# Routed feed-forward of a decoder: wide sorted rows, residual and norm inside the experts' stream, first product with features on partitions

## What was changed

The sorted rows are 132 elements wide: 128 features, the row's probability and its own row number. The expert's result, times the probability, plus the row, is normalised right in the loop over pairs, and an indirect store puts each row at its place in the output, so the second DRAM buffer and the gather are gone; rows that pad a tile go behind the output. All 40 sorted tiles have a place of their own on chip and are loaded four at a time. The first product has the weights as the stationary operand and the rows as the moving one, so its result has features on partitions and needs no turning; for that ScalarE copies the expert's first weights to a fixed tile, and the bias is picked for each tile ahead of the loop. Loops are unrolled and every wait is on a constant. In the head the rows are loaded without a ring and the transposes run through six banks of PSUM. The diff, cut to its core:

```diff
+    W = 132
+    PM, ID = D, D + 1
+    GROUP = 4
+    XB, HR, RING = 6, 3, 3
     rows_in = x_in.rearrange("b t d -> (b t) d").rearrange("(u j p) d -> u p j d", p=P, j=NT)
-    rows_out = x_out.rearrange("b t d -> (b t) d").rearrange("(u j p) d -> u p j d", p=P, j=NT)
-    x_sorted = nc.dram_tensor("x_sorted", [SLOTS * P, D], F32, kind="Internal").ap()
-    y_sorted = nc.dram_tensor("y_sorted", [SLOTS * P, D], F32, kind="Internal").ap()
-    sorted_in = x_sorted.rearrange("(u j p) d -> u p j d", p=P, j=2)
-    sorted_out = y_sorted.rearrange("(u j p) d -> u p j d", p=P, j=2)
+    x_sorted = nc.dram_tensor("x_sorted", [SLOTS * P, W], F32, kind="Internal").ap()
+    sorted_in = x_sorted.rearrange("(g j p) d -> g p j d", p=P, j=GROUP)
...
+        x = s.sb("x", [P, NTILE, W])
+        xT = [s.sb(f"xT{u}", [P, NT * P]) for u in range(U)]
...
+        b1p = s.sb("b1p", [P, SLOTS, FC, E])
+        b1s = s.sb("b1s", [P, SLOTS, FC])
+        xs = s.sb("xs", [P, SLOTS, W])
+        to = s.sb("to", [P, SLOTS], mybir.dt.uint32)
         xsT = [s.sb(f"xsT{k}", [P, 2 * P]) for k in range(2)]
+        hb = [[s.sb(f"hb{k}{t}", [P, FC, P]) for t in range(2)] for k in range(2)]
+        g = [[s.sb(f"g{k}{t}", [P, FC, P]) for t in range(2)] for k in range(2)]
+        xb = [s.sb(f"xb{k}", [P, 2, D]) for k in range(2)]
+        r = [s.sb(f"r{k}", [P, 2, D]) for k in range(RING)]
...
+        hps = [s.ps(f"hps{t}", [P, FC, P]) for t in range(HR)]
+        yps = [s.ps(f"yps{k}", [P, 512]) for k in range(2)]
+        turned = [xps[0][:], xps[1][:]] + [a[:].rearrange("p c t -> p (c t)") for a in hps] + [yps[0][:]]
+
...
+            for u in range(2, U):
+                sp.dma_start(x[:, u * NT:(u + 1) * NT, 0:D], rows_in[u]).then_inc(x_ld[u], 16)
+            sp.wait_ge(filled, 2)
+            sp.dma_start(x_sorted.rearrange("(n p) d -> p n d", p=P), xs[:]).then_inc(zeroed, 16)
             ahead.load(sp)
             for dst, src in experts:
                 sp.dma_start(dst[:], src).then_inc(f_ld, 16)
+            sp.wait_ge(zeroed, 16)
             sp.wait_ge(scattered, 16 * NTILE)
+            for i in range(SLOTS // GROUP):
+                sp.dma_start(xs[:, i * GROUP:(i + 1) * GROUP, :], sorted_in[i]).then_inc(xs_ld[i], 16)
+            for k in range(RING):
+                sp.wait_ge(x_st[k], 32 * len(range(k, SU, RING)))
 
...
+            for u in range(U + 2):
+                if u < U:
+                    turn(u)
+                if u >= 2:
+                    logits(u - 2)
+
...
+            def turn_sorted(u):
+                pe.wait_ge(xs_ld[2 * u // GROUP], 16)
+                ahead_of(pe, xsT_done, u - 1)
+                for t in range(2):
+                    m = pe.transpose(xps[u % 2][:, t * P:(t + 1) * P], xs[:, 2 * u + t, 0:D], ident[:])
+                m.then_inc(xsT_mm, 1)
+
+            def hidden(u):
+                pe.wait_ge(xsT_done, u + 1)
+                for t in range(2):
+                    n = 2 * u + t
+                    pe.wait_ge(w1t_done, n + 1)
+                    ahead_of(pe, hb_done, n - HR + 1)
+                    for c in range(FC):
+                        m = pe.matmul(hps[n % HR][:, c, :],
+                                      w1t[u % 2][t][:, c * P:(c + 1) * P],
+                                      xsT[u % 2][:, t * P:(t + 1) * P], start=True, stop=True)
+                    m.then_inc(h_mm, 1)
+
+            def outward(u):
+                ex = [pe.value_load(expert[0:1, 2 * u + t:2 * u + t + 1], min_val=0, max_val=E - 1) for t in range(2)]
+                ahead_of(pe, r_done, u - 1)
+                for t in range(2):
+                    pe.wait_ge(g_done, 2 * u + t + 1)
+                    for c in range(FC):
+                        m = pe.matmul(yps[u % 2][:, t * D:(t + 1) * D], g[u % 2][t][:, c, :],
+                                      w2[:, bass.ds(ex[t], 1), c * D:(c + 1) * D].rearrange("p a d -> p (a d)"),
+                                      start=(c == 0), stop=(c == FC - 1))
+                m.then_inc(y_mm, 1)
+            for v in range(SU + 2):
+                if v < SU:
+                    turn_sorted(v)
+                if 1 <= v <= SU:
+                    hidden(v - 1)
+                if v >= 2:
+                    outward(v - 2)
 
...
+            def first_weights(u):
+                ex = [sc.value_load(expert[0:1, 2 * u + t:2 * u + t + 1], min_val=0, max_val=E - 1) for t in range(2)]
+                for t in range(2):
+                    ahead_of(sc, h_mm, 2 * u + t - 3)
+                    A(w1t[u % 2][t][:], w1[:, bass.ds(ex[t], 1), :].rearrange("p a f -> p (a f)"),
+                      ACT.Copy).then_inc(w1t_done, 1)
+
+            first_weights(0)
+
+            def turn_sorted(u):
+                sc.wait_ge(xsT_mm, u + 1)
+                ahead_of(sc, h_mm, 2 * (u - 1))
+                A(xsT[u % 2][:], xps[u % 2][:, 0:2 * P], ACT.Copy).then_inc(xsT_done, 1)
+
+            def hidden(u):
+                for t in range(2):
+                    sc.wait_ge(hb_done, 2 * u + t + 1)
+                    ahead_of(sc, y_mm, u - 1)
+                    A(g[u % 2][t][:], hb[u % 2][t][:], ACT.Gelu_apprx_tanh).then_inc(g_done, 1)
+
+            def normalise(u):
+                k = u % RING
+                sc.wait_ge(shift_done, u + 1)
+                ahead_of(sc, x_st[k], 32 * (u // RING))
+                for t in range(2):
+                    i = A(xo[k][:, t, :], r[k][:, t, :], ACT.Identity, bias=shift[k][:, t:t + 1],
+                          scale=rstd[k][:, t:t + 1])
+                i.then_inc(xo_done, 1)
+            for v in range(SU + 3):
+                if v < SU:
+                    turn_sorted(v)
+                if 1 <= v < SU:
+                    first_weights(v)
+                if v >= 3:
+                    normalise(v - 3)
+                if 1 <= v <= SU:
+                    hidden(v - 1)
 
...
+            dve.wait_ge(exp_done, 1)
+            done("sum", V.tensor_reduce(sm[:], df[:], axis=AX.X, op=ALU.add))
+            for u in range(U):
+                dve.wait_ge(x_ld[u], 16)
+            done("rec", V.reciprocal(x[:, :, PM], sm[:]))
+            done("ids", V.tensor_copy(x[:, :, ID:W], ids[:].unsqueeze(2).broadcast_to([P, NTILE, W - ID])))
+
...
+            done("chosen", V.tensor_tensor(ended[:], expf[:].unsqueeze(2).broadcast_to([P, SLOTS, E]),
+                                           index[:, 0:E].unsqueeze(1).broadcast_to([P, SLOTS, E]), ALU.is_equal))
+            done("b1p", V.tensor_tensor(b1p[:], ended[:].unsqueeze(2).broadcast_to([P, SLOTS, FC, E]),
+                                        b1[:].unsqueeze(1).broadcast_to([P, SLOTS, FC, E]), ALU.mult))
+            done("b1s", V.tensor_reduce(b1s[:], b1p[:], axis=AX.X, op=ALU.add))
+
+            def targets(i):
+                dve.wait_ge(xs_ld[i], 16)
+                V.tensor_copy(to[:, i * GROUP:(i + 1) * GROUP], xs[:, i * GROUP:(i + 1) * GROUP, ID]).then_inc(to_done, 1)
+
+            def hidden(u):
+                for t in range(2):
+                    n = 2 * u + t
+                    dve.wait_ge(h_mm, n + 1)
+                    ahead_of(dve, g_done, n - 3)
+                    V.tensor_tensor(hb[u % 2][t][:], hps[n % HR][:], b1s[:, n, :].unsqueeze(2).broadcast_to([P, FC, P]),
+                                    ALU.add).then_inc(hb_done, 1)
+
+            def residual(u):
+                ex = [dve.value_load(expert[0:1, 2 * u + t:2 * u + t + 1], min_val=0, max_val=E - 1) for t in range(2)]
+                for t in range(2):
+                    n = 2 * u + t
+                    i = V.scalar_tensor_tensor(xb[u % 2][:, t, :], b2[:, bass.ds(ex[t], 1), :].rearrange("p a d -> p (a d)"),
+                                               xs[:, n, PM:PM + 1], xs[:, n, 0:D], ALU.mult, ALU.add)
+                i.then_inc(xb_done, 1)
+
+            def outward(u):
+                k = u % RING
+                dve.wait_ge(y_mm, u + 1)
+                dve.wait_ge(xb_done, u + 1)
+                ahead_of(dve, xo_done, u - RING + 1)
+                for t in range(2):
+                    i = V.scalar_tensor_tensor(r[k][:, t, :], yps[u % 2][:, t * D:(t + 1) * D],
+                                               xs[:, 2 * u + t, PM:PM + 1], xb[u % 2][:, t, :], ALU.mult, ALU.add)
+                i.then_inc(r_done, 1)
+                dve.wait_ge(r_done, u + 1)
+                for t in range(2):
+                    i = V.bn_stats(stats[:, t, :], r[k][:, t, :])
+                i.then_inc(st_own, 1)
+                dve.wait_ge(st_own, 2 * u + 1)
+                for t in range(2):
+                    i = V.bn_aggr(mv[k][:, t, :], stats[:, t, :])
+                i.then_inc(st_own, 1)
+                dve.wait_ge(st_own, 2 * u + 2)
+                V.tensor_scalar_add(mv[k][:, :, 1], mv[k][:, :, 1], EPS).then_inc(var_done, 1)
+
+            def shifted(u):
+                k = u % RING
+                dve.wait_ge(rstd_done, u + 1)
```

(202 more changed lines are left out.)

147 lines of the change are left out of this document (6 added, 141 removed).

## The program it belongs to

```python
def _L0_ffn_ref(x, switch_w, switch_b, w1, b1, w2, b2):
    E, F = (8, 512)
    t = x.reshape(-1, d)
    route_prob = jax.nn.softmax(t @ switch_w + switch_b, axis=-1)
    route_prob_max = jnp.max(route_prob, axis=-1)
    routes = jnp.argmax(route_prob, axis=-1)
    for e in range(n_experts):
        h = jax.nn.gelu(t @ w1[e] + b1[e])
        y = h @ w2[e] + b2[e]
        out = jnp.where((routes == e)[:, None], y, out)
    return (out * route_prob_max[:, None]).reshape(b, s, d)

x = _layernorm(x + _L0_attn_ref(x, ...))
x = _layernorm(x + _L0_xattn_ref(x, ctx_768, ...))
x = _layernorm(x + _L0_ffn_ref(x, ...))      # the stage that changes
x = _layernorm(x + _L1_attn_ref(x, ...))
x = _layernorm(x + _L1_xattn_ref(x, ctx_768, ...))
x = _layernorm(x + _L1_ffn_ref(x, ...))
```

## Where the time went without the edit

| | us |
|---|---|
| time before, median of 3 | 1723.63 (1717.94 to 1725.7) |
| the profiled execution's own time | 1712.86 |
| its span in the profile | 1711.1 |
| TensorE busy | 1248.1 (73%) |
| VectorE busy | 1171.9 (68%) |
| ScalarE busy | 790.5 (46%) |
| GpSimd busy | 843.8 (49%) |
| mean granted clock of TensorE | 0.853 of full speed |

### One profiled run, no edit

One profiled execution on the slowest core, in us unless ns is written; L12 is line 12 of the kernel. 1 busy time (PEld: TensorE's weight loads), 2 busy tenths in 40 slices (PEclk: granted clock), 3 DMA queues, 4 the chain that ended last, 5 costly groups with the idle time before them and its releaser, 6 DMA issues. The chain is left out here.

```text
span 1711.1 us, 24889 instructions
## 1 busy us (share of the span) xinstructions
PE 1248.1 (73%) x7364; PEld 698.3 (41%) x7365; DVE 1171.9 (68%) x2248; ACT 790.5 (46%) x1281; POOL 843.8 (49%) x889
## 2 busy tenths in 40 slices
PE   4789988998974989996548950289999995674333
PEld 1334443344422556664426630145555553442221
DVE  1799999999993368886414444366776762677886
ACT  3778678767840234442123320046666674222322
POOL 1798898998982033433151136376666640220000
PEclk9899999999997899998569985589999998555666
DMA  4121133123203000000721112100000001111111
GB/s 141 47 99 63 61 100 106 45 74 104 87 21 75 0 15 27 23 24 20 262 98 45 48 40 64 46 11 11 17 17 14 8 8 31 31 37 50 37 45 35
DMA packets 87900, 89.26 MB, mean 52 GB/s; under 512 B 9952, under 2 KB 76064, under 8 KB 87168
## 3 DMA queue, kind: packets, MB, share of 16 engines
q1 hardware_dynamic: 83648, 79.44, 14.8%
q0 software_dynamic: 3008, 6.82, 1.4%
q10 hardware_dynamic: 1152, 1.85, 0.3%
HBM read 67.90 MB, written 20.19 MB: 51 GB/s over the span
## 5 line engine op out<-in xcount | busy, mean ns | idle before, releaser
L655 POOL TENSOR_TENSOR mb_g<-mb_h,mb_crep 128x1024 f32<-128x1024 f32 x128 | 300.5, 2362 | 52.1 <-DVE mb_h L586 44.1
L586 DVE TENSOR_TENSOR_SCAN mb_h<-mb_dA,mb_dBx 128x1024 f32<-128x1024 f32 x128 | 291.3, 2276 | 9.0 <-issue 8.1
L349 PE MATMUL mb_yps<-mb_g,mb_ident 128*128 128x512 f32 x512 | 247.2, 606 | 27.4 <-POOL mb_g L655 27.4
L579 DVE TENSOR_TENSOR mb_dBx<-mb_du,mb_dBx 128x1024 f32<-128x1024 f32 x128 | 154.8, 1209 | 39.7 <-POOL mb_du L687 32.6
L459 ACT ACTIVATE mb_dA<-mb_dl,mb_a_neg 128x510 f32<-128x510 f32 x256 | 166.1, 709 | 21.0 <-DVE mb_h L586 18.7
L1885 DVE TENSOR_REDUCE sa_mx<-sa_mps 128x3 f32<-128x384 f32 x256 | 130.5, 551 | 55.0 <-PE sa_mps L1695 52.9
L1812 ACT ACTIVATE sa_p<-sa_sps 128x384 f32<-128x384 f32 x256 | 112.1, 493 | 95.6 <-PE sa_sps L1711 93.9
L349 PEld LDWEIGHTS mb_yps<-mb_g,mb_ident 128*128 128x128 f32 x512 | 96.1, 191 | 121.1 <-issue 68.1
L989 POOL TENSOR_TENSOR xa_e<-xa_e,xa_rc 128x1024 f32<-128x1024 f32 x32 | 60.2, 1903 | 113.3 <-DVE xa_rc L964 113.3
L336 PE MATMUL mb_dBx<-mb_bc,mb_sel 128*128 128x512 bf16 x256 | 78.2, 388 | 11.6 <-DVE mb_h L586 11.6
L157 POOL TENSOR_TENSOR qf_rstd<-qf_mv,qf_half_neg 128x4 f32<-128x4 f32 x8 | 8.1, 1007 | 145.1 <-DVE qf_mv L141 145.1
(11 more groups left out here) (347 smaller groups left out, 3013.4 us busy)
## 6 DMA issues: line engine op xcount, KB each, us to landing
mb_crep<-mb_c_rows SPq DMA_DIRECT2D x64, 512.0 KB, 4.0
ff_w<-ff_w_w SPq DMA_DIRECT2D x2, 2048.0 KB, 14.7
x_sorted<-ff_zeros SPq DMA_DIRECT2D x1, 2560.0 KB, 11.4
ff_xs<-x_sorted SPq DMA_DIRECT2D x20, 128.0 KB, 2.1
y_sorted<-ff_ys POOLq DMA_DIRECT2D x20, 128.0 KB, 2.2
mb_xt<-x SPq DMA_DIRECT2D x8, 256.0 KB, 4.1
x<-mb_xo SPq DMA_DIRECT2D x8, 256.0 KB, 2.3
xa_xt<-x SPq DMA_DIRECT2D x16, 128.0 KB, 2.1
```

Source lines behind the costliest of these rows:

```text
L349: m = pe.matmul(yps[:], ident[:], g[S % R][:, e, :], start=False, stop=(i == Q - 1 and e == 1))
L579: V.tensor_tensor(dBx[S % RP][:], du[j][:].unsqueeze(1).broadcast_to([P, 2, N]), dBx[S % RP][:], ALU.mult).then_inc(dBx_done, 1)
L586: V.tensor_tensor_scan(h[S % R][:].rearrange("p e n -> p (e n)"), dA[S % R][:].rearrange("p e b t -> p (e b t)"), dBx[S % RP][:].rearrange ...
L655: G.tensor_tensor(g[S % R][:], h[S % R][:], crep[:, 2 * i:2 * i + 2, :], ALU.mult).then_inc(g_done, 1)
```

## Forecast, written ahead of the run

TensorE was to set the loop's pace; 6 us saved there and 6 us added at the end left the 72 us behind the loop as gain: 1724 - 72 = 1652 us. Predicted 1651 us, 1633 to 1672 in 8 of 10 cases.

## On the chip

New time over old: 0.9636, so faster.

| | before | after |
|---|---|---|
| time, median of 4 | 1721.84 us | 1658.62 us (1657.59 to 1661.83) |
| ratio | 1 | 0.9636, 95% interval 0.9608 to 0.9664 |
| span in the profile | 1711.1 us | 1657.5 us |
| routed stage, first load to first load of the next stage | 276.1 us | 212.2 us |

What follows compares the result with a forecast made beforehand.

Steps and rivals of the forecast that it cites:

- a stream that runs as one chain above 8.8 us a pair: Experts' loop: five engines chained, not overlapped, use up the saving above 8.8 us; 9.4 us gives about 1735 us; slower 0.03.
- The head: Router and sorting scatter at the routed stage's start: kept, with its 32 indirect stores; moves by a microsecond at most.
- The second stretch disappears: Behind the experts' loop: 72 us of gather, residual and norm go, as the norm moves into the stream.
- TensorE was to set the pace: Experts' loop: a pair falls from 5.53 us to 5.0 us, or 5.2 us with friction, without transposes of g.
- the other engines to fit below: Experts' loop: VectorE 4.1 us a pair, less a copy; GpSimd two scatters, 2.5 us a pair, and a power.
- 6 us off the loop: Experts' loop: twenty pairs save 20 x 0.3 = 6 us.
- The 5.0 us: TensorE's pair in the new loop: products 2.05 + 2.05, transposes of x 0.38, issue 0.5 us.
- The last norm and scatter: End of the routed stage: exposed behind the loop, they cost 6 us more than the old last store.

## Looking back

### Why the prediction was right in total and wrong in the loop and at the end

The prediction said 1651 us, within 1633 to 1672, and surely faster; 1658.6 us was measured. The main cause of the gain is the one it named. Residual, norm and placing of the rows ran behind the experts' loop, with TensorE idle; now they run inside it, and the time from the end of the last product to the next stage fell from 75.8 to 15.8 us. That is 60 of the stage's 64 us. The rest is 2.8 us from the first load of sorted rows to the first pair's second product (13.3 us before, 10.5 us after), whose cause was not isolated, and 1.3 us in the loop itself. The side on which it could have gone wrong, a stream that runs as one chain above 8.8 us a pair, did not come: a pair takes 5.54 us.

That the loop takes all this in without getting longer is the joint work of both parts. With the first product left as it was and everything else changed, a pair takes 6.79 us instead of 5.54 us, the kernel needs 1683.7 us, and the stretch from the first load of sorted rows to the next stage is 156.7 us, against 194.8 us before and 130.6 us after. With the first product alone turned round in the old kernel, in the order I gave the copies, the time is 1716.1 us against 1722.5 us. Turning it is worth 7 us of that stretch in the old kernel, where its weight copies stood in a chain TensorE, VectorE, ScalarE of 5.17 us, and 26 us where VectorE sets the step, because it takes a copy of 0.69 us and about 0.5 us of register reads a pair off VectorE. What it is worth in the old kernel with the copies in a better place stays open.

Point by point:

- The head was to move by a microsecond at most: 81.4 us before and 81.6 us after. Right.
- "The second stretch disappears", the 72 us of gather, residual and norm: right, but for what the last pair still needs, see the last point.
- In the loop TensorE was to set the pace with 5.0 to 5.2 us a pair, and the other engines to fit below: wrong, and the step that failed. The forecast took 6 us off the loop; 1.3 us were measured. VectorE was judged by its busy time, at most 4.1 us a pair. Its work was 3.6 us, but its operations run in program order, and between them stand 0.77 to 0.84 us of waiting for GpSimd's power of the variance and 1.20 us of reading two registers, 5.54 us together. With the operation that uses the power moved two places back in VectorE's order, the step became 4.61 us and the kernel 1642.4 us; without the register reads (expert 0's second bias for every tile, so the kernel leaves out the choice) it became 4.25 us and 1631.7 us; without both 3.79 us and 1622.9 us. A fourth bank of PSUM, which removes a wait that TensorE shows, left the step at 5.5 us and the kernel at 1655.8 us, within the spread of its executions. That the new step equals the old one is chance: in the old one TensorE waited for no other engine, in the new one VectorE waits for neither TensorE nor ScalarE.
- The same step was wrong on TensorE as well, in the other direction. The 5.0 us were a sum of durations of rows plus half a microsecond of issue. Durations of neighbouring rows overlap; the same sum for the old pair, 1.98 + 0.38 + 2.05 + 1.04 + 0.5, gives 5.95 us and not the measured 5.53 us. From start to start, eight products take 1.79 us, not 2.05 us, and with VectorE's two waits gone TensorE's own register reads left no gap. Its floor is 3.79 us. The two errors hid each other: that 5.2 us lay near 5.54 us is luck. The Trainium skill, Perfetto Trace Analysis, section Identifying the Most-Contended Engine, says that matmul busy time is not a good measure of how close TensorE is to its limit, because pipelined instructions look smaller in the trace. The trace agrees with the warning and not with the reason: the rows' durations add up to 4.28 us where 3.79 us pass from start to start, so they look larger here. The section also takes busy share as the way to find the limiting engine among the others; here VectorE was busy for 69 of 124.6 us, less than ScalarE with 71 us, and still set the step, so the measurement decides against it.
- "The last norm and scatter" cost "6 us more than the old last store": mis-sized. Before, 3.8 us passed between the end of the last product and the start of the 72 us (1008.23 to 1012 us), so the forecast amounts to 9.8 us; 15.8 us were measured. VectorE was 2.1 us late when the last product was done, it took 2.5 us more to the shift and 0.9 us to the normalised rows, GpSimd then had the scatters of two pairs to issue, four in a row up to 1024.8 us, and from there to the next stage it is 6.2 us.

The sum: 72 us forecast (6 us from the loop, 72 us of the second stretch, less 6 us at the end), less 4.7 us in the loop and 6.0 us at the end, plus 2.8 us at the start, gives the 64 us of the stage. The forecast took its 72 us from 1724 us; the median before came out at 1721.8 us.

### What to carry to other kernels

When work is moved into a pipelined loop, add up each engine's queue in program order, waits on other engines and register reads included, and not its busy time: an operation that needs another engine's answer belongs as many places behind the question as that answer takes. Moving such an operation two places cost nothing and gave 16 us of 1658 us here. Take an engine's floor from start to start of neighbouring rows, and take a wait shown on one engine as a symptom until removing it has moved the step.

### What the runs showed of the hardware

- Two register reads by VectorE from a tile on chip, with the operations that depend on them right behind, kept it idle for 1.20 us, 22% of the step, with no engine named as releaser; in the kernel with the first product turned back they did so for 0.67 us behind a copy of 0.69 us and for 1.03 us at a second place. The Trainium skill, DMA: Bandwidth & Descriptors, section Latency and other measured facts, has about 600 ns as the floor of a tensor_load. It does not say whether such a read is meant; 1.20 us for two would fit, the 0.67 us shows that the idle time is not a fixed price, and no run reads one register alone. On TensorE their cost was not isolated: ahead of the product behind its reads it was idle, with no engine named, for nothing in the loop of 3.79 us, for 0.2 to 0.4 us in ten steps of the loop of 4.25 us, and for 0.50 to 0.69 us a pair in the loop before.
- A power over 128 x 2 elements kept GpSimd busy for 0.72 us and VectorE, which waited for it, idle for 0.77 to 0.84 us.
- An indirect store of 128 rows of 528 bytes held GpSimd for 0.98 us on average and of 512 bytes for 0.97 us; in the new loop, with rows of 512 bytes, it was 1.03 us, and 0.96 us for the last three, when VectorE had no work left.
